# Graph attention, linear attention and experts on one core: counts in four groups, early score rows, scaled gate, split last product

## The chip, the cores and the metric

One core of a Trainium2 chip runs the whole kernel in one launch. The time is the device time of a launch in microseconds (us); the number given is the median of several runs. The engines are TensorE (PE), VectorE (DVE), ScalarE (ACT), GpSimd (POOL) and SyncE (SP); each works through its own list of instructions in order, and they wait for each other at semaphores.

## The reference

For 625 nodes of 768 features and 20625 edges (src, dst, sorted by dst):

```
xn = layernorm(x)
x1 = relu(xn @ W_ah + b_ah)
for i in 0..2:                     # graph attention, 4 heads of 192
    h = x1 @ W_i                   # heads
    e = leaky_relu((h*a_src).sum(-1)[src] + (h*a_dst).sum(-1)[dst])
    p = exp(e - segment_max(e, dst));  alpha = p / segment_sum(p, dst)[dst]
    xs_i = relu(segment_sum(alpha * h[src], dst) + b_i)
g = relu(concat(xs) @ W_out + b_out)
q, k, v = xn @ w_qkv               # 12 heads, linear attention
x = x + g + mix(q, k, v) @ w_proj + b_proj
y = layernorm(x)                   # per row
y = global_layernorm(y + channel_attention(y) @ W2 + b2)
gate = softmax(mean(y @ r_w + r_b));   i1, i2 = top_2(gate)
m = sum over i1, i2 of gate_i * (gelu(y @ fc_i + b) @ proj_i + b)
out = x + global_layernorm(m + y)
```

## The kernel before

The edges are turned into a 625 x 625 matrix of counts (how many edges lead from a src to a dst), so that each head's attention is dense: for a tile of 125 dst nodes, `prob` = exp(score - maximum) * count, and an `agg` step multiplies it with h.

Every large product is made in full precision from rounded parts, `hi` and `lo`: three matmuls (hi x hi, lo x hi, hi x lo) per 128 rows of the contraction. `f_product` (L930) gives features by nodes in 128 x 314 pieces (36 matmuls for 768 rows, 72 for the second expert product), `t_product` (L941) gives nodes by features, 125 x 384 (18 matmuls). A weight piece lands as `w_raw` (SyncE's queue), ScalarE rounds it to `w_hi`, and VectorE makes `w_lo` = w_raw - w_hi. `pump` does this ahead of use.

`plan()` writes one list of steps, and every engine walks through it in the same order: 12 `ah` products, 30 `h` products (layer, pair of heads g, node tile t) with counting work between them, then `mix` products, head maxima, softmax and `agg` steps, `wo`, `proj`, the second attention (`qk`, `v`, `av`, `mT`), `w2`, `gate`, and the experts. Some VectorE and GpSimd work is hung onto steps by tables: `MAX_AFTER` says behind which step the maxima of a head (`head_max`, L1587) are made, `SOFT` places the parts of the softmax.

**Counts.** A one-hot row tile `oh_s` (128 edges x 625 src) and a one-hot window tile `oh_d` (128 edges x dst) are multiplied; their product adds 128 edges to the counts. A dst tile of 125 has two windows (64 and 61), which go to PSUM partitions 0 and 64; windows differ in which edges they take. A chunk is a slot behind a product step: three groups, each of two windows, that is twelve matmuls (L1067). Six chunks per dst tile; a loop (L1084) whose number of passes is computed from the edges, one pass at least, handles the rest, and one matmul pair (L1090) adds the self loops. VectorE makes the one-hots one chunk ahead (`make_chunk`, L1624 and L1631).

**Score rows.** While `h` products run, VectorE sums h with a_src and a_dst (L1770, `asd`). After the last one, a transposition (`asT`, L953 on `asd`) gives rows of all 12 heads, GpSimd stores them (`as_scr`) and loads each row as `as_row` over 128 partitions. `mz` holds per node score and maximum; `mzT` transposes it; `rows` come back from it.

**Gate.** After `w2`, `global_sums` and `mean_and_var` give mean and 1/deviation of z, `gl_rstd` comes from GpSimd, `gl_ready` from VectorE (`ln_scale`, `ln_bias`, L1894 and L1895). Then ScalarE makes y_hi from z (L1433), VectorE y and y_lo, and both split the first expert's first weight piece, which is chosen from `first_raw` by the index of the expert (L1444, L1901).

**Experts.** A loop of four: 12 `c` products of hidden features with gelu on ScalarE (L1480) and VectorE, then 6 `fo` products, which VectorE adds into `y_fm` (L1971). The tail takes statistics again, transposes `y_fm`, scales, adds `x2` and stores five output tiles.

Of the kernel before, what the change touches and what calls it, by code (L numbers as in the profile page):

```python
# [15 lines left out]
ALU = mybir.AluOpType  # L16
# [21 lines left out]
LAST_ORDER = [t for group in LAST_TILES for t in group]  # L38
GELU_C, GELU_A = 0.7978845608028654, 0.044715

WIN = (64, 61)
GROUPS = 3
CHUNKS = 6
SPAN = GROUPS * CHUNKS // 2
ECW = 2 * EP + SPAN

# [3 lines left out]
AHEAD = 3  # L50
WARM_AFTER = (6, 2, 8)
# [5 lines left out]
FIRST_CHUNK = 4  # L57
# [22 lines left out]
def plan():  # L80
# [62 lines left out]
    between = {(half, fo): (lambda: some_count(1)) for half in range(2) for fo in range(KC) if half or fo >= FIRST_CHUNK}  # L143
    def use_banks(*which):
# [4 lines left out]
                (0, 2): lambda: x_step("xnT", 4, where=[6, 7]), (0, 3): lambda: use_banks(0, 1, 2, 3, 6, 7)}  # L149
# [17 lines left out]
    x_step("asT")  # L167
# [18 lines left out]
    ft(1), gt(0, 0, 0), gt(0, 0, 1), gt(0, 0, 2)  # L186
    x_step("mzT", 1)
    agg(2)
# [54 lines left out]
    f_step("v", 4)  # L243
    x_step("av", 4)
    f_step("v", 5)
    for t in range(3):
        x_step("mT", t)
# [6 lines left out]
def pump_at(kind, name, args, n0):  # L254
# [5 lines left out]
    if name == "proj" and args not in ((1, NT - 2), (1, NT - 1)):  # L260
# [12 lines left out]
MAX_AFTER = {("mix", 0, 0): (0,), ("mix", 0, 1): (1,), ("mix", 1, 0): (2,), ("mix", 1, 1): (3,),  # L273
             ("mzT", 0): (4, 5), ("mix", 2, 2): (6,), ("agg", 1): (7,),
             ("wo", 0, 0, 1): (8,), ("wo", 0, 0, 3): (9,), ("agg", 5): (10,), ("wo", 0, 1, 2): (11,)}
AS_ROW_AT = {2: (8, 9), 4: (10, 11)}
# [26 lines left out]
def gnn_block(nc, a, out):  # L303
# [88 lines left out]
    bounds = small("bounds", [5, 3], I32)  # L392
    bsm = small("bsm", [5, 16])
    e_ends = small("e_ends", [EP, 2])
    row_t = small("row_t", [12, N])
# [27 lines left out]
    as_row = take("as_row", [128, 2, N])  # L423
# [5 lines left out]
    junk = take("junk", [125, 2, N], BF16)  # L429
    junk_a = at("junk_a", [128, TP], BF16, FCB)  # L430
# [7 lines left out]
    e_lo5 = take("e_lo5", [5, 2, 2, EP])  # L438
    assert 4 * N * 2 <= span([EP, 2, 256]) * 2 + span([5, 2, 2, EP])
    e_col = take("e_col", [128, 2, 2, ECW])  # L440
    iota = take("iota", [128, N], F16)
    iota_d = take("iota_d", [128, 2 * NT, 64], F16)
    iota_e = take("iota_e", [5, 2, EP])
    oh2_d = take("oh2_d", [128, 4, 64], F16)
# [3 lines left out]
    x_tm = take("x_tm", [125, NT, D])  # L448
    h_st = take("h_st", [125, 3, 2, GC + 1])
    junk1 = take("junk1", [125, 4, GC], BF16)  # L450
    oh_s = take("oh_s", [128, 4 * GROUPS, N], F16)
    oh_d = take("oh_d", [128, 4 * GROUPS, 64], F16)
    count_ds = take("count_ds", [128, N])
# [31 lines left out]
    with ctx:  # L485
# [13 lines left out]
        pads, e_col_set, chunk_tile, chunk_used = sem("pads"), sem("e_col_set"), sem("chunk_tile"), sem("chunk_used")  # L499
# [9 lines left out]
        y_split = sem("y_split")  # L509
# [27 lines left out]
        y_hi_ready = sem("y_hi_ready")  # L537
        y_fm_ready, z_set, y_pad = sem("y_fm_ready"), sem("z_set"), sem("y_pad")
        gate_in, gate_rows, gate_mm, gate_e_in, gate_e, gate_ready = (sem("gate_in"), sem("gate_rows"), sem("gate_mm"), sem("gate_e_in"),
# [8 lines left out]
                                                                  sem("lnw_set"), sem("x2_biased"))  # L548
        zw_ready, mean_set, tile_summed, out_ready, o_left = (sem("zw_ready"), sem("mean_set"), sem("tile_summed"),
# [84 lines left out]
        def _(sp):  # L634
# [45 lines left out]

            for i, t in enumerate(LAST_ORDER):
                sp.wait_ge(out_ready, i + 1)
                sp.dma_start(out[TT * t:TT * t + 112, :], x2[0:112, t, :]).then_inc(o_left, 16)
            sp.wait_ge(o_left, 32 * NT)

        @block.gpsimd
        def _(pool):
# [9 lines left out]
            pool.memset(e_col[:, :, :, EP:ECW], float(NO_EDGE)).then_inc(e_col_set, 1)  # L697
            pool.iota(iota_e[:, :, :], pattern=[[0, 2], [1, EP]], base=0, channel_multiplier=0, allow_small_or_imprecise_dtypes=True)
            pool.iota(bsm[:, 0:2], pattern=[[WIN[0], 2]], base=0, channel_multiplier=TT, allow_small_or_imprecise_dtypes=True)
            pool.iota(bsm[:, 2:4], pattern=[[WIN[1], 2]], base=WIN[0], channel_multiplier=TT,  # L700
                      allow_small_or_imprecise_dtypes=True).then_inc(consts, 1)
            pool.iota(iota[:, :], pattern=[[1, N]], base=0, channel_multiplier=0, allow_small_or_imprecise_dtypes=True)
            pool.iota(iota_d[:, :, :], pattern=[[TT, NT], [WIN[0], 2], [1, 64]], base=0, channel_multiplier=0,
# [39 lines left out]

            pool.wait_ge(pads, 2)
# [10 lines left out]

            def load_as_row(j):
                if j >= 2:
                    pool.wait_ge(head_maxed, NT * (j - 1))
                pool.dma_start(as_row[:, j % 2, :], as_scr[j:j + 1, :].to_broadcast([128, N])).then_inc(asrow_loaded[j % 2], 16)
# [31 lines left out]
            def store_mz(layer):  # L791
                wait_freed(pool, ("mzT", layer))
                pool.dma_start(mz_scr[layer], row_t[0:2 * GH, :]).then_inc(row_stored, 16)
                pool.wait_ge(row_stored, 16 * (layer + 2))
# [1229 lines left out]
```

## Time and profile before

| | us |
|---|---|
| runs (3) | median 1243.4, from 1243.08 to 1244.96 |
| the profiled execution | 1241.7 |
| its span in the trace | 1239.8 |
| TensorE's mean granted clock, share of full | 0.986 |
| TensorE busy in the span | 1189.1 |
| VectorE busy | 752.0 |
| ScalarE busy | 492.3 |
| GpSimd busy | 163.3 |

Busy times are sums over the span of one execution; an engine can be busy and still be waited for by none. The stages in the trace, in us from the span's start: layer norm and `ah` to 64.4, `h` with counts to 201, score rows, mix and attention heads to about 496, `wo`, `proj` and `qk` to 622, second attention to 675, `w2` to 707.6, gate to 735.4, experts to 1224.9, tail to 1239.8.

### The profile page before, as it was taken

The numbers are of one execution on the slowest core, as the hardware profiler recorded it, in microseconds if no ns is written. First come the engines' busy times: TensorE is split into PE (matmuls) and PEld (weight loads), VectorE is DVE, ScalarE is ACT, GpSimd is POOL, SyncE is SP. The second block draws the span as 40 slices with busy tenths as digits, with TensorE's granted clock in tenths as the row PEclk, the third lists the DMA queues.
The fourth block names the chain that finished last, engine by engine and source line by source line (L and its number), as shares of the span: only waits on it lengthen the run. The fifth ranks groups of instructions, "written<-read, shape, count | busy, mean of one in ns | idle before, by whom it ended". The sixth has DMA issues, their size and how long they took to land.

```text
span 1239.8 us, 20133 instructions
## 1 busy us (share of the span) xinstructions
PE 1189.1 (96%) x7847; PEld 1150.7 (93%) x7847; DVE 752.0 (61%) x1538; ACT 492.3 (40%) x761; POOL 163.3 (13%) x240
## 2 busy tenths in 40 slices
PE   7999999898999999999998889999999999999997
PEld 7887878898999999999997889999999999999996
DVE  6889884987697746375332577624652465236743
ACT  5421223267836746122123067413641364136510
POOL 3022322633211201013002010100000000000000
PEclk9999999899999999999999989999999999999998
DMA  6324434654642523632223352222222222222211
GB/s 158 115 72 120 104 86 126 184 166 103 135 124 75 134 63 110 174 97 83 77 71 130 103 140 84 70 77 77 77 77 77 77 77 77 77 70 71 70 33 62
DMA packets 142411, 121.06 MB, mean 98 GB/s; under 512 B 12208, under 2 KB 133172, under 8 KB 142322
## 3 DMA queue, kind: packets, MB, share of 16 engines
q1 hardware_dynamic: 125980, 79.60, 22.6%
q0 software_dynamic: 16016, 39.86, 12.1%
q8 instruction: 62, 1.02, 0.3%
q10 hardware_dynamic: 326, 0.37, 0.2%
q14 instruction: 27, 0.22, 0.1%
HBM read 106.74 MB, written 12.93 MB: 97 GB/s over the span
## 4 chain that ended last, share of the span: by engine, by line
PE 76%; DVE 10%; ACT 3%; DMA 3%; issue 3%; POOL 2%; DVEq 1%; SPq 0%; ACTq 0%; POOLq 0%
PE ps L930 48%; PE ps L941 18%; PE ps L1033 6%; PE ps L1067 1%; DVE w_lo L1510 1%; DVE oh_s L1631 1%; DVE junk L1587 1%; DMA o_scr<-o_fm 1%; DVE prob L1568 1%; PE ps L953 1%; DVE junk L1770 1%; PE ps L1127 1%; DMA as_row<-as_scr 1%; DVE stats L1527 0%; DMA rows<-mz_scr 0%
## 5 line engine op out<-in xcount | busy, mean ns | idle before, releaser
L930 PE MATMUL ps<-f_hi,w_hi 128*128 128x314 f32 x1008 | 246.1, 314 | 8.6 <-DVE w_lo L1901 5.8
L930 PE MATMUL ps<-f_hi,w_lo 128*128 128x314 f32 x1008 | 241.8, 310 | 0.0
L930 PE MATMUL ps<-f_lo,w_hi 128*128 128x314 f32 x1008 | 241.6, 309 | 0.0
L1510 DVE TENSOR_TENSOR w_lo<-w_raw,w_hi 128x768 fp32r<-128x768 f32 x185 | 177.9, 987 | 35.2 <-ACT w_hi L1253 34.8
L941 PE MATMUL ps<-w_hi,f_hi 128*125 128x384 f32 x540 | 186.0, 344 | 2.8 <-issue 1.6
L930 PEld LDWEIGHTS ps<-f_hi,w_hi 128*128 128x128 f32 x1008 | 174.7, 192 | 12.3 <-issue 10.0
L941 PE MATMUL ps<-w_lo,f_hi 128*125 128x384 f32 x540 | 182.3, 338 | 0.0
L941 PE MATMUL ps<-w_hi,f_lo 128*125 128x384 f32 x540 | 182.2, 337 | 0.0
L930 PEld LDWEIGHTS ps<-f_lo,w_hi 128*128 128x128 f32 x1008 | 174.1, 192 | 0.0
L930 PEld LDWEIGHTS ps<-f_hi,w_lo 128*128 128x128 f32 x1008 | 173.3, 191 | 0.0
L1463 ACT ACTIVATE w_hi<-w_raw 128x768 fp32r<-128x768 f32 x90 | 73.6, 840 | 167.8 <-PE ps L930 167.8
L930 PE MATMUL ps<-hid_lo,w_hi 128*128 128x314 f32 x576 | 131.2, 309 | 0.0
L930 PE MATMUL ps<-hid_hi,w_hi 128*128 128x314 f32 x576 | 130.9, 308 | 0.0
L930 PE MATMUL ps<-hid_hi,w_lo 128*128 128x314 f32 x576 | 130.6, 308 | 0.0
L1971 DVE SCALAR_TENSOR_TENSOR y_fm<-ps,gate_col,y_fm 128x626 f32<-128x626 f32 x24 | 20.9, 870 | 154.0 <-PE ps L930 154.0
L941 PEld LDWEIGHTS ps<-w_hi,f_hi 128*125 128x125 f32 x540 | 100.0, 185 | 9.9 <-issue 8.0
L1253 ACT ACTIVATE w_hi<-w_raw 128x768 fp32r<-128x768 f32 x95 | 75.6, 837 | 71.6 <-PE ps L941 54.5
L1033 PE MATMUL ps<-h_tm,prob 125*125 125x193 f32 x600 | 103.2, 333 | 0.2 <-DVE prob L1577 0.2
L1033 PEld LDWEIGHTS ps<-h_tm,prob 125*125 125x125 f32 x600 | 100.7, 192 | 1.0 <-DVE prob L1577 0.7
L941 PEld LDWEIGHTS ps<-w_lo,f_hi 128*125 128x125 f32 x540 | 100.1, 185 | 0.0
L941 PEld LDWEIGHTS ps<-w_hi,f_lo 128*125 128x125 f32 x540 | 100.0, 185 | 0.0
L930 PEld LDWEIGHTS ps<-hid_hi,w_lo 128*128 128x128 f32 x576 | 96.9, 190 | 0.0
(257 smaller groups left out, 1527.2 us busy)
## 6 DMA issues: line engine op xcount, KB each, us to landing
w_raw<-in_L_ffn_proj_w_dram SPq DMA_DIRECT2D x48, 384.0 KB, 3.4
w_raw<-in_L_ffn_fc_w_dram SPq DMA_DIRECT2D x47, 384.0 KB, 3.7
w_raw<-in_L_ffn_W_w_dram SPq DMA_DIRECT2D x24, 384.0 KB, 4.1
rows<-mz_scr POOLq DMA_DIRECT2D x24, 312.5 KB, 5.5
w_raw<-in_L_gnn_W_dram SPq DMA_DIRECT2D x18, 384.0 KB, 3.9
w_raw<-in_L_mix_w_qkv_dram SPq DMA_DIRECT2D x18, 384.0 KB, 6.8
w_raw<-in_L_gnn_W_out_dram SPq DMA_DIRECT2D x18, 384.0 KB, 4.5
h_scr<-h_st POOLq DMA_DIRECT2D x30, 188.5 KB, 5.2
```

The source lines that it names most:

```text
L930: ins = pe.matmul(ps[:, b + o:b + o + HT], w, x[:, k, c0:c0 + HT], start=(k == 0 and i == 0), stop=(k == nk - 1 and i == 2))
L941: ins = pe.matmul(ps[0:TT, b:b + 384], x, w, start=(k == 0 and i == 0), stop=(k == KC - 1 and i == 2))
L953: ins = pe.transpose(ps[0:m, b + 12 + TT * t:b + 12 + TT * t + TT], src(t), ident[0:TT, 0:TT])
L1033: ins = pe.matmul(ps[0:TT, AGG + 256 * d:AGG + 256 * d + GC + 1], prob[:, i, TT * d:TT * d + TT], h_tm[:, j % 2, i, :], start=(i == 0 and ...
L1067: ins = pe.matmul(ps[64 * d:64 * d + WIN[d], b + c0:b + c0 + w], oh_d[:, od + GROUPS * d, 0:WIN[d]], oh_s[:, o + d, c0:c0 + w], start=(c = ...
L1127: ins = pe.matmul(ps[:, b + 128 * hp:b + 128 * hp + 128], q_tm[:, t, 128 * hp:128 * hp + 128], k_tm[:, t, 128 * hp:128 * hp + 128], start= ...
L1253: act.activation(w_hi[:, n % RING, :], w_raw[:, n % RAW, :], ACT.Copy).then_inc(w_hi_ready, 1)
L1463: act.activation(w_hi[:, k % RING, :], w_raw[:, k % RAW, :], ACT.Copy).then_inc(w_hi_ready, 1)
L1510: return dve.tensor_tensor(w_lo[:, n_slot, :], w_raw[:, n_raw, :], w_hi[:, n_slot, :].bitcast(F32), ALU.subtract)
L1568: dve.scalar_tensor_tensor(out=prob[:, i, :], in0=rows[0:TT, j % 2, 1, :], scalar=n_as02[:, i, j:j + 1], in1=prob[:, i, :], op0=ALU.add, o ...
L1587: dve.tensor_tensor_reduce(out=junk[:, (NT * j + d) % 2, :], in0=mask[:, d, :], in1=as_row[0:TT, j % 2, :], scale=1.0, scalar=NEG, op0=ALU ...
L1971: dve.scalar_tensor_tensor(out=v, in0=halves(1024 * p), scalar=gate_col[:, bass.ds(it, 1)], in1=v, op0=ALU.mult, op1=ALU.add).then_inc(fre ...
```

## The change

1. **Counts.** Four windows per dst tile (32, 32, 32, 29) at PSUM partitions 0, 32, 64, 96; edges in units of 128 of a sorted list, nine rounds per dst tile in five chunks (2, 2, 2, 2, 1), each round eight matmuls, one loop pass of a round of its own. Chunks are made two ahead in a ring of four rounds; in every other round the fourth row tile comes from ScalarE (Square, then Relu of 1 - x). `oh_d` of a dst tile is made at once. The number of passes is one for all tiles (a new short step `trips`). The first chunk moves to a slot behind the second half of `ah`; the last `ah` relu split stands ahead of the weight split there.
2. **Score rows.** `asT` in two: heads 0 to 3 behind h(1,0,1), stored and rows 0 and 1 loaded during the `h` products; the others at the old place. `MAX_AFTER`: head 4 to mix(1,1), head 7 to mix(3,2). `agg(2)` before `mzT(1)`.
3. **Attention.** The stores to `o_scr` go from ScalarE's queue instead of GpSimd's; `mT` 0 and 1 before and behind `av` 4.
4. **Gate.** z times the norm's weight is split in hi and lo during `w2` (ScalarE `f0_hi`, VectorE `zw_lo`). Mean and deviation enter by a scale and a bias of the c products' readers: a pad column N of f0 carries the bias part, and each c product has one more small ScalarE operation (`mix_t`). The first weight piece is split in two halves; y itself (`y_rows`) is made later; 4 + 5 matmuls of 128 columns (`WARM`) stand ahead of the first product.
5. **Tail.** The last product is made one column half after the other; mean3 comes from ScalarE; output tile 4 in two halves.

```diff
-WIN = (64, 61)
-GROUPS = 3
-CHUNKS = 6
-SPAN = GROUPS * CHUNKS // 2
+UNITS = 2 * EP
+NW = 4
+WIN = (32, 32, 32, 29)
+SPAN = 9
+CHUNKS = (SPAN + 1) // 2
+OH_RING = 4
+LOOK = 2
+WARM = (4, 5)
...
+                if (layer, g, t) == (1, 0, 1):
+                    x_step("asT", 0)
...
-MAX_AFTER = {("mix", 0, 0): (0,), ("mix", 0, 1): (1,), ("mix", 1, 0): (2,), ("mix", 1, 1): (3,),
-             ("mzT", 0): (4, 5), ("mix", 2, 2): (6,), ("agg", 1): (7,),
+MAX_AFTER = {("mix", 0, 0): (0,), ("mix", 0, 1): (1,), ("mix", 1, 0): (2,), ("mix", 1, 1): (3, 4),
+             ("mzT", 0): (5,), ("mix", 2, 2): (6,), ("mix", 3, 2): (7,),
...
+                    for r in ROUNDS[c]:
+                        n = SPAN * j + r
+                        pe.wait_ge(round_made, n + 1)
+                        if r % 2 == 0:
+                            pe.wait_ge(round_made_act, CHUNKS * j + c + 1)
                         for c0, w in ((0, 512), (512, N - 512)):
-                            for d in range(2):
-                                ins = pe.matmul(ps[64 * d:64 * d + WIN[d], b + c0:b + c0 + w], oh_d[:, od + GROUPS * d, 0:WIN[d]],
-                                                oh_s[:, o + d, c0:c0 + w], start=(c == 0 and i == 0), stop=False,
-                                                skip_group_check=True)
+                            for d in range(NW):
+                                ins = pe.matmul(ps[32 * d:32 * d + WIN[d], b + c0:b + c0 + w], oh_d[:, j % 2, d, r, 0:WIN[d]],
+                                                oh_s[:, NW * (n % OH_RING) + d, c0:c0 + w], start=(r == 0), stop=False,
+                                                skip_group_check=True)
...
+                for r in ROUNDS[c]:
+                    n = SPAN * j + r
+                    if n >= OH_RING:
+                        dve.wait_ge(round_used, n - OH_RING + 1)
+                    for d in range(NW if r % 2 else NW - 1):
+                        ins = dve.tensor_scalar(oh_s[:, NW * (n % OH_RING) + d, :], iota[:, :], e_col[:, 0, bass.ds(first[j][d] + r, 1)],
+                                                None, ALU.is_equal)
+                    ins.then_inc(round_made, 1)
...
-                wait_freed(pool, ("av", hp))
-                pool.dma_start(o_scr[128 * hp:128 * hp + 128, :], o_fm[:, hp % 2, 0:N]).then_inc(o_stored[hp % 2], 16)
...
+                    act.dma_start(o_scr[128 * hp:128 * hp + 128, :], o_fm[:, hp % 2, 0:N]).then_inc(o_stored[hp % 2], 16)
...
+            for gate, n in ((gl_rstd, WARM[0]), (gl_ready, WARM[1])):
+                pe.wait_ge(gate, 1)
+                for _ in range(n):
+                    pe.matmul(ps[:, 0:128], ident[:, :], ident[:, :], start=True, stop=True)
...
+                        act.activation(b, ps[:, 1024 * p + 825:1024 * p + 826], ACT.Identity, bias=fcb[:, bass.ds(QC * it + c, 1)],
+                                       scale=gl[:, 18:19]).then_inc(g_b, 1)
...
+                    if (it, fo) == (3, KC - 1):
+                        f_product(1024 * p, slots, QC, hid_hi, hid_lo, halves=((2, 0),)).then_inc(last_half, 1)
+                        f_product(1024 * p, slots, QC, hid_hi, hid_lo, halves=((512, TP - HT),)).then_inc(filled[2 * p], 1)
```

What this does to the lists of instructions, at three places. First TensorE in a counting chunk behind an `ah` product; before, one group of the three of a chunk and the start of the second:

```order
L930 MATMUL ps<-f_hi,w_lo 128x314
L1067 MATMUL ps<-oh_s,oh_d 64x512
L1067 MATMUL ps<-oh_s,oh_d 61x512
L1067 MATMUL ps<-oh_s,oh_d 64x113
L1067 MATMUL ps<-oh_s,oh_d 61x113
L1067 MATMUL ps<-oh_s,oh_d 64x512
```

after, the first round of a chunk and the start of the second:

```order
L957 MATMUL ps<-f_hi,w_lo 128x314
L1103 MATMUL ps<-oh_s,oh_d 32x512 x3
L1103 MATMUL ps<-oh_s,oh_d 29x512
L1103 MATMUL ps<-oh_s,oh_d 32x113 x3
L1103 MATMUL ps<-oh_s,oh_d 29x113
L1103 MATMUL ps<-oh_s,oh_d 32x512 x3
L1103 MATMUL ps<-oh_s,oh_d 29x512
```

A pair of windows has become four, and a round of four windows stands where a group of two stood. Next the loop for what is left of a dst tile, on TensorE as well. Before:

```order
L1084 MATMUL ps<-oh_s,oh_d 64x512
L1084 MATMUL ps<-oh_s,oh_d 61x512
L1084 MATMUL ps<-oh_s,oh_d 64x113
L1084 MATMUL ps<-oh_s,oh_d 61x113
L1081 REGISTER_ALU
L1084 MATMUL ps<-oh_s,oh_d 64x512
L1084 MATMUL ps<-oh_s,oh_d 61x512
L1084 MATMUL ps<-oh_s,oh_d 64x113
L1084 MATMUL ps<-oh_s,oh_d 61x113
L1079 REGISTER_ALU
L1079 COMPARE_AND_BRANCH
L1090 MATMUL ps<-wide 125x512
```

after:

```order
L1117 MATMUL ps<-oh_s,oh_d 32x512 x3
L1117 MATMUL ps<-oh_s,oh_d 29x512
L1117 MATMUL ps<-oh_s,oh_d 32x113 x3
L1117 MATMUL ps<-oh_s,oh_d 29x113
L1113 REGISTER_ALU
L1113 COMPARE_AND_BRANCH
L1123 MATMUL ps<-wide 125x512
L1123 MATMUL ps<-wide 125x113
```

The register load at the loop's head is gone and the pass holds four windows once in place of two windows twice. Then VectorE at the gate, from `ln_scale` to the split of the first weight piece. Before:

```order
L1894 TENSOR_SCALAR ln_scale<-bias_col,gl 128x6
L1895 SCALAR_TENSOR_TENSOR ln_bias<-ln_scale,gl,bias_col 128x6
L1872 TENSOR_SCALAR y_fm<-z_fm,ln_scale,ln_bias 128x625
L1876 TENSOR_TENSOR f_lo<-y_fm,f_hi 128x625
L1899 TENSOR_LOAD gate_idx
L1899 ISA x2
L1901 ISA
L1901 TENSOR_TENSOR w_lo<-first_raw,w_hi 128x768
L1904 TENSOR_SCALAR gate_row<-gate_row 1x8
```

after:

```order
L2007 TENSOR_SCALAR ln_scale<-bias_col,gl 128x6
L2008 SCALAR_TENSOR_TENSOR ln_bias<-ln_scale,gl,bias_col 128x6
L2010 COPY gl<-gl 128x1
L2011 TENSOR_TENSOR gl<-gl 128x1
L2013 TENSOR_LOAD gate_idx
L2013 ISA x2
L2014 TENSOR_SCALAR z_mean_w<-ln_bias,gl 128x6
L2015 CAST f_hi<-z_mean_w 128x6
L2016 TENSOR_TENSOR f_lo<-z_mean_w,f_hi 128x6
L2020 ISA
L2020 TENSOR_TENSOR w_lo<-first_raw,w_hi 128x384
L2020 ISA
L2020 TENSOR_TENSOR w_lo<-first_raw,w_hi 128x384
```

The pass over y and its split no longer stand ahead of the weight piece; five small operations on gl and on the pad column do, and the split is in two parts.

## Rows read from the trace of the kernel before

**Rows 1.** Stretches of the span: us; busy PE, PEld, DVE, ACT, POOL; clock; DMA

```profile
64.40:201.00 136.60, 130.05 (x882) 109.17 (x883) 113.27 (x477) 31.92 (x54) 35.85 (x32) 1.00 0.38 100
201.00:335.00 134.00, 125.73 (x803) 122.77 (x804) 105.82 (x194) 79.23 (x142) 51.41 (x80) 0.96 0.58 151
707.60:735.40 27.80, 19.81 (x150) 18.97 (x149) 18.05 (x48) 13.88 (x19) 4.39 (x10) 0.82 0.43 115
735.40:1224.90 489.50, 489.50 (x3351) 489.50 (x3351) 248.97 (x332) 196.94 (x280) 4.71 (x3) 1.00 0.25 72
```

**Rows 2.** Waits from 64 to 201 us: total us, times, longest

```profile
PE ps L1067 <- DVE oh_s L1631: 3.8, 7, 0.8
DVE junk L1770 <- ACT h_st L1363: 20.2, 17, 3.7
```

**Rows 3.** Timeline around the first h product: start, us, engine, [idle before it, releaser]

```profile
64.22 0.62 DVE L1624 TENSOR_TENSOR oh_d<-iota_d,e_col 128x192 f16<-128x192 f16 x2
64.40 0.41 PE L941 MATMUL ps<-w_hi,f_hi 128*125 128x384 f32 x1 [1.64 <-issue]
...
68.28 1.00 PE L1067 MATMUL ps<-oh_s,oh_d 128*64 128x512 f16 x12
...
69.21 0.44 PE L941 MATMUL ps<-w_hi,f_hi 128*125 128x384 f32 x1
```

**Rows 4.** Groups of VectorE's instructions, 64.4 to 201 us: busy, mean ns, idle before

```profile
L1631 DVE TENSOR_SCALAR oh_s<-iota,e_col 128x625 f16<-128x625 f16 x138 | 44.3, 392 | 0.0
...
L1624 DVE TENSOR_TENSOR oh_d<-iota_d,e_col 128x192 f16<-128x192 f16 x46 | 14.3, 351 | 3.0 <-issue 3.0
```

**Rows 5.** Timeline, three waits between 201 and 335 us

```profile
212.31 0.81 DVE L1587 CUSTOM_DVE_ANT_0 junk<-mask,as_row 125x625 bf16<-125x625 bf16 x1 [6.46 <-DMA as_row<-as_scr]
...
236.11 1.20 PE L953 MATMUL ps<-ident,mz 125*8 125x125 f32 x5 [2.91 <-DVE mz L1597]
...
292.40 1.29 PE L953 MATMUL ps<-ident,g_tm 125*128 125x125 f32 x10 [4.00 <-DVE t_fm L1785]
```

**Rows 6.** Two stretches at half clock, columns as in rows 1

```profile
235.70:242.40 6.70, 5.99 (x23) 5.30 (x24) 6.60 (x13) 1.53 (x2) 2.93 (x7) 0.50 0.58 186
710.20:720.30 10.10, 4.27 (x27) 4.10 (x28) 8.32 (x23) 6.00 (x9) 0.57 (x1) 0.50 0.43 118
```

**Rows 7.** Timeline, second attention: stores of o_scr and the wait for m_tm

```profile
657.07 0.69 ACT L1428 ACTIVATE o_fm<-ps 128x626 f32<-128x626 f32 x1 [2.18 <-DMA o_scr<-o_fm]
...
658.42 1.09 POOL L876 DMA_DIRECT2D m_tm<-o_scr  x2 [2.69 <-DMA o_scr<-o_fm]
...
659.50 0.58 POOL L868 DMA_DIRECT2D o_scr<-o_fm  x1
...
672.00 0.83 PE L947 MATMUL ps<-ident,m_tm 125*128 125x125 f32 x6 [1.70 <-DMA m_tm<-o_scr]
```

**Rows 8.** Timeline at the gate, up to the reading of the first expert product

```profile
713.63 0.91 ACT L1433 ACTIVATE f_hi<-z_fm,ln_bias,ln_scale 128x625 fp32r<-128x625 f32 x1 [23.31 <-DVE ln_bias L1895]
...
715.56 0.96 DVE L1901 TENSOR_TENSOR w_lo<-first_raw,w_hi 128x768 fp32r<-128x768 f32 x1
...
716.87 0.86 PE L930 MATMUL ps<-f_hi,w_hi 128*128 128x314 f32 x2 [5.79 <-DVE w_lo L1901]
...
724.54 0.46 PE L930 MATMUL ps<-f_hi,w_hi 128*128 128x314 f32 x2
...
733.77 0.78 ACT L1480 ACTIVATE gel_x<-ps,fcb 128x626 f32<-128x626 f32 x1 [1.14 <-DVE gl L1923]
```

**Rows 9.** Timeline in the experts, where the c products give way to fo

```profile
788.05 1.69 DVE L1955 SCALAR_TENSOR_TENSOR hid_lo<-gel_u,hid_hi 128x626 fp32r<-128x626 f32 x2
...
793.70 0.87 DVE L1971 SCALAR_TENSOR_TENSOR y_fm<-ps,gate_col,y_fm 128x626 f32<-128x626 f32 x1 [3.08 <-PE ps L930]
```

**Rows 10.** Timeline at the tail: the last product's reader and the sums behind it

```profile
1224.99 0.87 DVE L1971 SCALAR_TENSOR_TENSOR y_fm<-ps,gate_col,y_fm 128x626 f32<-128x626 f32 x1 [7.52 <-PE ps L930]
...
1227.97 0.38 PE L987 MATMUL ps<-gl,ones 128*128 128x2 f32 x2 [0.25 <-DVE gl L1546]
```

More of the change, by code:

```diff
@@ L140, in some_count @@
                 x_step("countT", *a)
-    between = {(half, fo): (lambda: some_count(1)) for half in range(2) for fo in range(KC) if half or fo >= FIRST_CHUNK}
+    between = {(half, fo): (lambda: some_count(1)) for half in range(2) for fo in range(KC) if half}
     def use_banks(*which):
@@ L243, in plan @@
     f_step("v", 4)
+    x_step("mT", 0)
     x_step("av", 4)
+    x_step("mT", 1)
     f_step("v", 5)
-    for t in range(3):
-        x_step("mT", t)
+    x_step("mT", 2)
     x_step("av", 5)
@@ L391, in gnn_block @@
     pb = small("pb", [128, 2 * KC])
[L392 to L395, printed above, removed]
+    bounds = small("bounds", [NW * NT, 1], I32)
+    trips_i = small("trips_i", [1, 1], I32)
+    bsm = small("bsm", [NW * NT, 8])
+    tile_of = small("tile_of", [NW * NT, 2])
+    e_ends = small("e_ends", [EP, 2, 2])
+    row_t = small("row_t", [2 * GH, N])
     relu_t = small("relu_t", [128, 2, TP])
@@ L809, in _ @@
             store_y(0)
+            pool.wait_ge(row_stored, 32)
             load_as_row(4)
@@ L1048, in _ @@
                     for w in range(2):
-                        ins = pe.matmul(ps[0:5, b + 96 * w:b + 96 * w + EP], e_ends[0:EP, w:w + 1].to_broadcast([EP, 5]),
-                                        ident[0:EP, 0:EP], start=True, stop=True)
+                        for h in range(2):
+                            o = b + 96 * (2 * w + h)
+                            ins = pe.matmul(ps[0:NW * NT, o:o + EP], e_ends[0:EP, w, h:h + 1].to_broadcast([EP, NW * NT]),
+                                            ident[0:EP, 0:EP], start=True, stop=True)
                     ins.then_inc(filled[b // 512], 1)
+                elif name == "trips":
+                    pe.wait_ge(spans_ready, 1)
+                    pe.transpose(ps[0:1, b:b + NW * NT], bsm[:, 7:8], ident[0:NW * NT, 0:NW * NT]).then_inc(filled[b // 512], 1)
                 elif name == "biasT":
@@ L1326, in _ @@
                     normalize(3, x_tm, x_tm)
-                if name == "count":
+                if name == "chunk":
+                    m = CHUNKS * args[0] + args[1] + LOOK
+                    if m < CHUNKS * NT:
+                        make_last(m)
+                elif name == "count":
                     j, = args
+                    if j == 0:
+                        pump(n0)
                     wait_filled(act, job)
@@ new lines, in make_chunk @@
+                    if j == 0:
+                        first.append([])
+                        for d in range(NW):
+                            load_first(0, d)
+                    if j >= 2:
+                        dve.wait_ge(round_used, SPAN * (j - 1))
+                    for d in range(NW):
+                        dve.tensor_tensor(oh_d[:, j % 2, d, :, :], iota_d[:, NW * j + d:NW * j + d + 1, :].broadcast_to([128, SPAN, 32]),
+                                          e_col[:, 1, bass.ds(first[j][d], SPAN)].to_broadcast([128, SPAN, 32]), ALU.is_equal)
@@ L1724, in _ @@
+                            ins.then_inc(oh_ready[j], 1)
+                    n = CHUNKS * j + c + LOOK
+                    if n < CHUNKS * NT and (j, c) != (0, CHUNKS - 1):
                         make_chunk(n)
@@ L1852, in _ @@
                     ins = dve.bn_stats(stats[:, 2 * fo + half, :], z_fm[:, fo, c0:c1])
+                    if (fo, half) not in ((0, 0), (KC - 1, 1)):
+                        zw_lo(*((fo - 1, half) if fo else (KC - 1, 0)))
                     if half:
```

416 lines of the change are left out of this document (246 added, 170 removed).

## The prediction

> **What bounds the kernel now.** I read the view by stretch first. From 735.40 to 1224.90 us TensorE is busy for all 489.50 us at full clock, so the experts take what their matmuls take, and nothing the change does around them can shorten them [rows 1]. The time to be won lies elsewhere. From 64.40 to 201.00 us TensorE is busy 130.05 of 136.60 us, but not only with the products that the result needs: between them stand the counting matmuls. VectorE is busy 113.27 us there, 83%. From 201.00 to 335.00 us TensorE is busy 125.73 of 134.00, and from 707.60 to 735.40 (the gate) 19.81 of 27.80, at a mean clock of 0.82 [rows 1].
>
> The view of waits says who is late in the counting stretch: TensorE stood 3.8 us in seven pieces for VectorE's one-hot rows, while VectorE itself stood 20.2 us for ScalarE's copy of an h product, which follows TensorE [rows 2]. So TensorE sets the pace, and VectorE has about a sixth of its time in reserve. The timeline gives the price of a counting slot: its twelve matmuls begin at 68.28 and the next product at 69.21, so 0.93 us [rows 3]. Of these, three groups of 625 columns at one column per cycle of 2.4 GHz are 3 x 0.26 = 0.78 us; the other 0.15 us is the passage to and from the small matmuls. Were the two windows of a group worked one after the other, the slot would need 1.56 us, so the two column halves of the array do work side by side. The grouped lines give VectorE's prices: one row tile of one-hots 44.3/138 = 0.32 us, one window tile 14.3/46 = 0.31 us, and 3.0 us of idle time put down to "issue" ahead of the latter, where registers are loaded [rows 4].
>
> **Counts (the large term).** Before: 90 groups in 30 slots and 10 groups in five loop passes, 100 in all. After: 45 rounds in 25 slots and 5 in the loops, 50 in all; a loop pass holds one round in place of two groups. No trace here shows four column groups. If they work side by side as two do, a round is 0.26 us. Bounds: 0.26 below, and 4 x 0.26 = 1.04 above (one after the other). I take 0.26, since it is the behaviour of the row nearest in form [rows 3]. Matmuls: -50 x 0.26 = -13.0. Five slots fewer: -5 x 0.15 = -0.8. Of the 3.8 us of waits for one-hots about two thirds go with a second chunk of lead: -2.5 [rows 2]. The last relu split now stands ahead of a weight split and a chunk's one-hots; at 64.40 TensorE had waited 1.64 us at this place, and VectorE was already at a window tile (64.22) [rows 3]; of the 1.64 I take -0.9. Two more short transposition steps (trips; the first four heads' score rows), their waits, and two more bounds matmuls: +1.0, bounded by 0 and by that 1.64. Sum -16.2, taken as -16.
>
> Can VectorE follow? Row tiles: 180 become 155, as ScalarE makes 25: -25 x 0.32 = -8.0. Window tiles: 60 of 192 elements become 20 of 288, -60 x 0.31 + 20 x 0.47 = -9.2. Register loads: 15 become 21; ten stood ahead of the 3.0 us of idle time, 0.3 each, so +1.8 [rows 4]. That is -15.4 in all, and 113.3 - 15.4 = 97.9 us in a stretch of 136.6 - 16 = 120.6 is 81%, as now. ScalarE's new 50 short operations (31.92 busy of 136.60 [rows 1]) have room. Range of this term: -9 (VectorE late) to -20 (every wait gone).
>
> The Trainium skill, page "TensorE: Matmul & The Clock Gate", section "Part 3: Packing small matmuls", gives a measured speedup of 2.38 for three matmuls of 32 columns of weights packed side by side, which is 79% of the full factor. At that efficiency a round would take an estimated 0.33 us rather than 0.26, and the 50 rounds 3.3 us more: the sum below would end at 1222 instead of 1219. The twelve matmuls in 0.93 us above leave no room for so large a loss with two groups, so the trace speaks for the lower price there.
>
> **Score rows and head maxima.** Now VectorE waits 6.46 us at 212.31 for the first score row; TensorE waits 2.91 at 236.11 for mz and 4.00 at 292.40 for t_fm [rows 5], and it ran 6.70 us at half clock around the first of these, losing half of it, 3.35 [rows 6]. After: rows 0 and 1 are there before the stretch begins, so head maxima can start some 6 us earlier, and head 7's, five tiles of up to 0.81 us each [rows 5] and four small operations, stand behind t_fm. Bounds: 0, and -(2.91 + 3.35 + 4.00) = -10.3. VectorE is busy 105.82 of 134.00 us here [rows 1] in bursts, head 4's maxima (4 us) now stand ahead of the second mix part's work, and the probabilities behind head 7 come 4 us later, so most of the lead is spent again. I take a third: -3.5.
>
> **Attention.** The output copy ends at 657.76, but GpSimd issues its store at 659.50, behind two loads of its own, and TensorE waits 1.70 us at 672.00 for m_tm [rows 7]. Issued by ScalarE the store starts 1.7 us sooner; but mT 0 and 1 now stand earlier too. I take -1.2 (0 to -3.5, the wait twice over). The Trainium skill, page "Trainium Kernel Development and Optimization", section "Key Constraints", says that transfers issued from these engines' queues run on the same 16 DMA engines, so that another issuer saves only issue time; by that rule this part gives nothing and the sum 1220. The row shows the store late by what stands ahead of it in its queue, which is issue time in this sense.
>
> **Gate.** The first expert product starts at 716.87, after 5.79 us idle, when the split of its first weight piece ends; the second starts at 724.54, the clock being half from 710.20 to 720.30 [rows 6, 8]. ScalarE began with a 0.91 us pass over z at 713.63, ahead of its part of the weight piece. After: that pass is gone and the split is by halves, which saves up to 0.9 + 0.5 us; on VectorE five short operations (gl and the pad column) take the place of the pass over y and its split. So the product can start at about 715.7, -1.2. Nine warm matmuls stand in the idle time, so that more of the first 3.4 us run at full clock: half of these, -1.7. And the other splits of y no longer stand between: its later waits, -0.4. Taken -3.3 (-1 to -5). A bound of its own: ScalarE took up the first product's output only at 733.77, having waited for the mixed bias [rows 8]; that is moved ahead, but its loads, five w pieces and six y rows still have to pass VectorE in 12 us.
>
> **Experts.** Each of 48 c products gets a small ScalarE operation and a wait. ScalarE is busy 196.94 of 489.50 [rows 1]. In a block's end, hid_lo is there at 788.05 + 1.69 = 789.74, while the product that uses it ends ahead of 793.70, and its last of twelve steps, of six matmuls of 489.50/3351 = 0.146 us [rows 1], begins 0.9 earlier, near 792.7: 2.9 us to spare [rows 9]. So 0 (to +2, where the cover is gone: four blocks by 0.5).
>
> **Tail.** The last product by halves lets VectorE do half of its last product's work (0.87 us, and its statistics) early, but the mean is waited for only 0.25 us at 1227.97 [rows 10]; ScalarE takes over two short operations behind it. -0.4 (0 to -1). The five output tiles stay one after the other on VectorE.
>
> Sum: -16 - 3.5 - 1.2 - 3.3 + 0 - 0.4 = -24.4. The profiled execution took 1241.7, so 1217.3; the median of the runs, 1243.4, lies 1.7 above it, so **1219**.
>
> **Rivals.**
> - *VectorE becomes the bound in the h stretch.* For it: only a sixth of reserve, a product and its slot together then take 120.6/30 = 4.0 us, which must see up to seven row tiles (2.2 us), four dot sums and a weight split, and register loads whose price I took at 0.3 us; two stalls made up the 3.0 us, so it may be 1.5, and six more loads then cost 7 us more [rows 4]. Against it: the proportions stay as they are. Time: 1219 + 7 = 1226. Chance 0.15.
> - *Four column groups overlap only by twos*, 0.52 a round: the matmul gain of 13.0 is gone: 1232. Chance 0.05.
> - *The four go one after the other* (the case on the other side): 50 x 1.04 = 52 us instead of the present 100 x 0.26 = 26, so +26 in place of -13: 1219 + 39 = 1258. It decides from the round on at which the whole gain of 24.4 is eaten: 0.26 + 24.4/50 = 0.75 us. For it only that no row shows four; against it that two do not. Chance 0.02; 0.03 more for a slower kernel or an unchanged one for a cause I don't see.
> - *More comes than I count*: -20, -7 for the score rows, -5 at the gate, -3.5 and -1: 1207. Chance 0.13, since I took a third of bounds that may fall whole.
>
> **How the numbers follow.** My forecast has 0.62, with a range of its own of 1213 to 1224. Outside 1209 to 1230 lie about half of the case with more gain, the second and third rivals and a little of the first, some 0.18 together. A change of 0.2% (2.5 us) is about what a measurement of this kernel can tell. All cases but the column groups in sequence and part of the unseen ones are faster: 0.95; same 0.02; slower 0.03.
>
> **What the profile after would show.** A slot's two rounds in about 0.67 us from first matmul to next product (1.2 would be pairs, 2.2 sequence); the stretch of the h products ending 16 us sooner; VectorE's wait for ScalarE's h copy still near a sixth of it, not gone, and waits of TensorE for one-hots below 2 us; VectorE's wait at the first head maximum gone and the t_fm wait under 1 us; the first expert product near 715.7 on the old scale, and the experts' stretch still 489.5 us. I am wrong if rounds take over 0.4 us, or if TensorE waits for one-hots or h copies by more than 5 us.

## The result, and the profile after

The changed kernel takes 1234.68 us (median of 5 runs, 1233.26 to 1237.92); the kernel before, with further runs beside it, 1243.4 (1242.35 to 1244.96). The ratio is 0.9934, 95% interval 0.9921 to 0.9948: faster by 0.66%, 8.7 us. The forecast was 24.4 us and 1219, with a range from 1209 to 1230. The direction was right; the size was a third of what was forecast, and the time lies outside the range.

The profiled execution took 1233.26 us, with a span of 1231.4, 8.4 us shorter than the 1239.8 before. Where they went is read from four points in both traces: the transposition of asd behind the last h product, the first `wo` product, the sums behind `w2`, and those behind the last expert product.

| stretch of the span | before | after | measured | forecast |
|---|---|---|---|---|
| start to the last asT | 200.98 | 187.89 | -13.1 | -16 |
| to the first wo product | 133.28 | 143.25 | **+10.0** | -3.5 |
| to the sums behind w2 | 373.31 | 372.64 | -0.7 | -1.2 |
| to the sums behind the experts | 517.15 | 513.10 | -4.1 | -3.3 |
| to the end | 15.1 | 14.5 | -0.6 | -0.4 |

The view by stretch of the changed kernel (us; busy PE, PEld, DVE, ACT, POOL; clock; DMA) answers to [rows 1, 6]:

```profile
60.53:187.89 127.36, 120.39 (x901) 105.45 (x900) 99.06 (x423) 59.33 (x93) 40.66 (x35) 0.97 0.41 109
187.89:331.14 143.25, 124.19 (x799) 121.86 (x800) 105.13 (x192) 79.18 (x142) 45.61 (x77) 0.95 0.52 136
313.50:323.70 10.20, 4.61 (x19) 4.26 (x20) 6.07 (x10) 9.03 (x17) 0.00 (x0) 0.50 0.87 198
```

In the second stretch TensorE has about as much to do as before (busy 124.2 us against 125.7) and is idle for 19 us of it. A further 10.2 us run at half clock; TensorE is busy for 4.6 us of these. The view of waits over the whole span names the waits:

```profile
PE ps L980 <- ACT g_tm L1495: 7.3, 1, 7.3
PE ps L1117 <- DVE oh_d L1837: 7.0, 4, 3.6
PE ps L957 <- DVE t_fm L1907: 4.4, 1, 4.4
...
PE ps L1060 <- DVE prob L1669: 3.0, 4, 1.3
PE ps L980 <- ACT k_fm L1472: 2.7, 1, 2.7
```

The first two did not stand in the forecast; the third stood there only as lead that is spent. The counting slot, on which its largest term rested, is as forecast, in the timeline of the changed kernel:

```profile
68.40 0.72 PE L1103 MATMUL ps<-oh_s,oh_d 128*32 128x512 f16 x16
...
69.06 0.44 PE L968 MATMUL ps<-w_hi,f_hi 128*125 128x384 f32 x1
...
80.39 0.45 PE L1103 MATMUL ps<-oh_s,oh_d 128*32 128x512 f16 x8
80.78 0.44 PE L968 MATMUL ps<-w_hi,f_hi 128*125 128x384 f32 x1
```

Sixteen matmuls, two rounds of four windows, fill 0.66 us, where twelve took 0.93 [rows 3]. The fifth chunk of a tile has one round and fills 0.39, so the second round costs 0.27 us. Four column groups work side by side.

**The first missed wait: rows that come back late.** The timeline around the second mzT, with the idle time ahead of an instruction and its releaser in brackets:

```profile
288.33 0.70 PE L980 MATMUL ps<-ident,mz 125*8 125x125 f32 x5
...
299.77 0.67 ACT L1458 ACTIVATE row_t<-ps 8x625 f32<-8x625 f32 x1
...
300.73 0.55 POOL L825 DMA_DIRECT2D mz_scr<-row_t  x1 [27.47 <-ACT row_t L1458]
...
312.55 0.82 ACT L1325 ACTIVATE prob<-rows,n_as 125x625 f32<-125x625 f32 x1 [9.87 <-DMA rows<-mz_scr]
...
316.41 1.27 PE L980 MATMUL ps<-ident,g_tm 125*128 125x125 f32 x5 [7.31 <-ACT g_tm L1495]
```

With mzT(1) behind agg(2), its transposition is later by the aggregate itself, and ScalarE's copy of it stands behind g_tm copies and the next head's softmax, 11.4 us after it. GpSimd has waited 27.47 us to store it, the loads of head 4's rows follow the store, ScalarE waits 9.87 us for them, and the g_tm copies that TensorE needs stand behind that wait on ScalarE's list.

**The second: the loop's one-hots.** Around the loop pass of a dst tile:

```profile
78.23 1.56 DVE L1720 TENSOR_TENSOR oh_d<-iota_d,e_col 128x288 f16<-128x288 f16 x4
79.71 2.13 DVE L1727 TENSOR_SCALAR oh_s<-iota,e_col 128x625 f16<-128x625 f16 x7
...
82.88 0.37 DVE L1836 TENSOR_SCALAR oh_s<-iota,e_col 128x625 f16<-128x625 f16 x1
...
84.74 0.45 PE L1117 MATMUL ps<-oh_s,oh_d 128*32 128x512 f16 x8 [0.52 <-DVE oh_d L1837]
```

Two chunks ahead means that the next tile's first chunk, the dearest one, is made one slot before the loop's tiles, from 78.23 to 81.8. The loop's begin only at 82.88, behind the sums of an h product. Here that costs 0.52 us; the longest of the four is 3.6.

**At the gate**, against [rows 8]:

```profile
708.41 4.18 PE L1210 MATMUL ps<-ident 128*128 128x128 f32 x18 [1.19 <-POOL gl L909]
...
710.20 0.94 ACT L1533 ACTIVATE w_hi<-first_raw 128x384 fp32r x2 [5.09 <-DVE gate_idx L2006]
...
711.29 1.03 DVE L2020 TENSOR_TENSOR w_lo<-first_raw,w_hi 128x384 fp32r<-128x384 f32 x2
```

The first half of the piece is split by 711.8, the first product starts at 712.24, 8.46 us behind the sums instead of 9.30, and takes 5.6 us instead of 7.7. From the second product on, what is left of the -4.1 is 1.1 us.

### The profile page after: what moved, and what is told of

Same layout as the page of the kernel before. It is cut to its first block, busy times and chain, and to the rows that moved or that the text cites. A ratio compares the mean times of both kernels' runs of the same rounds, so it can differ in the third digit from the quotient of the medians.

```text
span 1231.4 us, 20269 instructions
## 1 busy us (share of the span) xinstructions
PE 1174.2 (95%) x7875; PEld 1144.5 (93%) x7875; DVE 735.4 (60%) x1490; ACT 553.8 (45%) x866; POOL 162.7 (13%) x236
## 4 chain that ended last, share of the span: by engine, by line
PE 80%; DVE 7%; issue 5%; ACT 4%; DMA 2%; POOL 2%; DVEq 0%; SPq 0%; ACTq 0%; POOLq 0%
PE ps L957 51%; PE ps L968 20%; PE ps L1060 5%; PE ps L980 1%; PE ps L1103 1%; DVE w_lo L1602 1%; DVE junk L1679 1%; DVE prob L1660 1%; DMA rows<-mz_scr 1%; PE ps L1161 1%; ACT w_hi L1306 1%; DVE oh_s L1727 1%; DMA as_row<-as_scr 1%; DVE stats L1619 0%; ACT prob L1325 0%
## 5 line engine op out<-in xcount | busy, mean ns | idle before, releaser
L957 PE MATMUL ps<-hid_lo,w_hi 128*128 128x314 f32 x576 | 133.0, 309 | 0.0
```

Source lines behind the costliest of these rows:

```text
L957: ins = pe.matmul(ps[:, b + o:b + o + HT], w, x[:, k, c0:c0 + HT], start=(k == 0 and i == 0), stop=(k == nk - 1 and i == 2))
```

## The experiments

Each ratio is that of the kernel named to the kernel before, from its own runs on one chip; times of different groups of runs are compared by ratio. The stages come from one trace each, and one trace can differ from another by 2 or 3 us in a stretch whose code is the same (run eight shows it).

**One: mzT(1) ahead of agg(2) again.**

```diff
+    x_step("mzT", 1)
     agg(2)
-    x_step("mzT", 1)
```

> The changed kernel with one thing undone: mzT(1) stands ahead of agg(2) again, head 7's maxima stay behind mix(3,2). In the changed kernel TensorE waits 7.31 us at 316.41 for g_tm, behind rows that come back from memory late: ScalarE copies row_t only at 299.77, though its transposition ran at 288.33. Theory A (the place of mzT(1) holds the round trip of head 4's rows back): row_t is copied some 10 us sooner, the 7.3 us wait falls under 1 us, and the time falls by 5 to 8 us, to about 1228. Rival B (VectorE is late since head 7's maxima moved): the wait goes to mz instead, since mz would be made after the transposition is due, 3 to 5 us appear there and the time falls by 3 us at most.

Measured: 0.983 (0.981 to 0.9851), 1222.67 us: the exchange alone is worth 12 us, more than theory A said. The stretch from asT to the first wo product fell from 143.25 to 134.6 us, the span from 1231.4 to 1221.6. The second mzT and the copy of it:

```profile
282.00 1.20 PE L980 MATMUL ps<-ident,mz 125*8 125x125 f32 x5 [3.19 <-DVE mz L1689]
287.99 0.67 ACT L1458 ACTIVATE row_t<-ps 8x625 f32<-8x625 f32 x1
```

row_t is copied at 287.99 instead of 299.77, and the g_tm wait is gone. Rival B's wait is there too, 3.2 us for mz, but smaller than what went. All that the stretch lost is idle time. TensorE was busy for 124.15 us of it, as before (124.19), and its waits fell from 20.6 to 11.9 us: 7.3 went at g_tm, 2.7 at prob, 2.2 at k_fm and 1.4 at t_fm, while 3.2 came at mz and 1.7 at a t_fm wait ahead of the edited place. The clock gave nothing in this trace: two other stretches, of 6.8 and 3.4 us around the waits for t_fm and mz, now ran at half clock. The spans of the two traces differ by 9.8 us, the medians by 12; the intervals of the two ratios allow 9 to 17.

**Two: the same, and head 7's maxima behind agg(1) again.** `("mix", 3, 2): (7,)` becomes `("agg", 1): (7,)`.

> mzT(1) ahead of agg(2) and head 7's maxima behind agg(1), both as before the change; head 4 and the early score rows as changed. Theory A: as the run with mzT(1) alone for the 7.3 us, but the old wait for t_fm at the g_tm transpositions, 4.0 us before the change, comes back; time 1230. Rival B: with head 7 back nothing waits for mz, and this run is faster than the one with mzT(1) alone, by 2 us or more; 1227.

Measured: 0.9825 (0.9804 to 0.9846), 1221.96 us, not told apart from run one by its times. No mz wait is left, as Rival B said, and the wait for t_fm at the g_tm transpositions is 2.2 us, not the 4.0 of Theory A. The trace's stretch is 3.5 us shorter (131.1), but 1.8 us of that is the wait for t_fm near 224, ahead of the moved maxima, which was 6.1 us in run one and 4.2 here.

**Three: head 4's maxima behind mzT(0) again.** `("mix", 1, 1): (3, 4)` becomes `(3,)` and `("mzT", 0): (5,)` becomes `(4, 5)`.

> Only head 4's maxima put back behind mzT(0). Theory A: their 3.7 us and the 1.68 us that VectorE waits for their score row stand ahead of a weight split and of t_fm, for which TensorE waits 4.42 us at 225.08; that wait falls under 1 us and the time by 3 to 5 us, to about 1231. Rival B: the second mix part is late for its own reasons (mix factors of GpSimd), the wait stays over 3 us, and the time stays within 1 us of the changed kernel's.

Measured: 0.9925 (0.9908 to 0.9943), 1233.53 us; neither theory held. The wait at the third mix part goes as A said, and most of it comes back at the next wait for t_fm, 1.8 us before, 3.8 now:

```profile
PE ps L980 <- ACT g_tm L1495: 6.8, 1, 6.8
PE ps L980 <- DVE t_fm L1907: 3.8, 1, 3.8
...
PE ps L957 <- DVE t_fm L1907: 0.4, 1, 0.4
```

The 4.4 us wait looked like a loss of 4.4 us and was worth about one, within what the intervals leave open. In this trace the clock was at half for 13.7 us around the g_tm wait, where it was for 10.2 in the changed kernel.

**Four: the loop's one-hots one slot sooner.**

```diff
-                    if c == CHUNKS - 1:
+                    if c == CHUNKS - 2:
                         with dve.Fori(0, trips) as q:
```

> Only one thing changed against the changed kernel: VectorE makes the one-hots of a dst tile's loop pass one slot sooner, ahead of the next tile's first chunk instead of behind it. Theory A: TensorE's waits in the loop, 7.0 us in 4 pieces, come from the order on VectorE (four window tiles and seven row tiles of the next dst tile, 3.6 us, stand ahead of the loop's); they fall under 1.5 us and the time by 4 to 6 us, to about 1229.5. Rival B: VectorE is simply full over the stretch; the same sum of waits comes back at the chunks (over 4 us there) and the time falls by less than 2 us.

Measured: 0.9877 (0.986 to 0.9895), 1227.48 us. The last asT comes at 179.4 instead of 187.9, and TensorE's waits from 30 to 190 us are these, with none at the rounds or the loop but for a trifle:

```profile
PE ps L980 <- DVE asd L1892: 1.4, 1, 1.4
PE ps L968 <- issue: 1.2, 1, 1.2
PE ps L1103 <- issue: 0.2, 1, 0.2
```

VectorE was not full; it was in the wrong order. Rival B is out.

**Five: mzT(1), head 7 and the loop together** (the edits of two and four).

> mzT(1) ahead of agg(2), head 7 behind agg(1), and the loop's one-hots one slot sooner, together. If the two causes are separate, their gains add: 12.7 and 7.2 us off the changed kernel's 1234.7 give 1214.8. If they share a wait (a stretch that begins sooner meets VectorE's or the queues' lateness sooner), less than the sum comes: over 1218.

Measured: 0.9762 (0.9745 to 0.9778), 1212.89 us. The gains add: the ratios of runs two and four together give 0.9768.

**Six: head 4 put back too** (the edits of two, three and four).

> As the run before it, and head 4's maxima behind mzT(0) too, so that the whole schedule of head maxima is the old one and of part 2 of the change only the early score rows are left. Theory: the wait of 4.2 us for t_fm in front of the third mix part goes, as it did with head 4 alone (4.4 to 0.4), but most of it came back there as a wait for t_fm at the g_tm transpositions; 1 to 3 us faster than the run with head 4 as changed, 1213. Rival: with the other two undone nothing comes back, and all 4.2 us are won, 1210.5.

Measured: 0.9751 (0.9731 to 0.9772), **1211.5 us**, the fastest version found: 2.5% under the kernel before, where the changed kernel is 0.7% under it. The difference to run five lies inside the intervals. Its stretch from asT to wo takes 130.4 us, 2.9 less than before the change, and its waits there are close to those of before:

```profile
PE ps L980 <- DVE t_fm L1907: 4.2, 1, 4.2
PE ps L1060 <- DVE prob L1669: 1.7, 3, 1.0
```

**Seven: the early score rows undone as well.** asT(0) stands ahead of asT(1) behind the last h product, with its store and loads.

> As the run before it, but the first four heads' score rows made, stored and loaded behind the last h product again, as before the change, in two stores. Theory (the early rows are worth what TensorE waited for mz before the change, 2.91 us, and the half clock behind it, 3.4): 5 to 7 us slower than with early rows, and waits for mz of about 3 us at the first mzT come back. Rival (the lead is spent again, as forecast with a third of the bound): 2 to 4 us slower.

Measured: 0.9762 (0.9746 to 0.9778), 1213.0 us, not told apart from run six by its times. In the trace the stretch is 131.6 us against 130.4 with early rows; the six traces with early rows and this schedule lie between 129.9 and 130.8. So they are worth some 1.3 us in this arrangement (1.9 up to the first wo product), less than either theory said, and mz is waited for by only 0.2 us without them. Why the 2.9 us wait for mz [rows 5] stays away here was not tried.

**Eight: the changed kernel without warm matmuls.** `WARM = (4, 5)` becomes `(0, 0)`.

> The changed kernel without its nine matmuls of 128 columns ahead of the first expert product. With them the clock was full again from 712.83, half a microsecond behind the product's start at 712.24. Theory: without them the first product runs at half clock for its first microseconds, and 1 to 3 us are lost, all in the stretch from the last w2 product to the second expert product. Rival: the clock comes back just as early, since TensorE's 24 and 12 small matmuls stand there anyway, and the time is the same within 0.5 us.

Measured: 0.9945 (0.9928 to 0.9961), 1236.55 us, not told apart by its times. In the trace the clock is half until 719.63, 4.2 us into the first product, instead of 0.6; the product takes 7.2 us instead of 5.6, and the way from the sums behind w2 to those behind the experts 514.66 instead of 513.10, 1.6 us. The thirteen other traces with warm matmuls lie between 512.4 and 513.6 there, so the first theory holds by the traces. The product starts 8.43 us behind the sums here and 8.46 with them, so they do not delay it.

The same trace warns of small differences between traces. Its stretch from asT to the first wo product, which this edit doesn't touch, took 145.7 us instead of 143.25: around the same 7.3 us wait the clock stayed at half for another 3.4 us behind 323.70, where the changed kernel's trace was at full clock again:

```profile
323.70:327.10 3.40, 3.40 (x14) 3.40 (x13) 2.39 (x4) 3.37 (x6) 0.00 (x0) 0.50 0.64 137
```

**Nine: one chunk ahead, loop's one-hots sooner** (six, with `LOOK = 1`).

> The kernel with the old schedule of maxima, mzT(1) first and the loop's one-hots sooner (1211.5), with one-hots made one chunk ahead instead of two. Forecast had two thirds of the 3.8 us of waits for one-hots go with the second chunk of lead. If that is right, 2 to 4 us are lost, as waits at the rounds. Rival: with fewer one-hots to make VectorE keeps up with one chunk of lead too, and the time stays within 1 us: then the old waits went for lack of work and the longer lead only brought the late loop.

Measured: 0.9821 (0.9806 to 0.9836), 1220.58 us, about 9 us lost, more than either theory said. The waits from 30 to 190 us:

```profile
PE ps L1103 <- DVE oh_s L1726: 7.5, 8, 2.8
```

**Ten: all row tiles from VectorE** (six, without ScalarE's 25).

> The same base (1211.5), with all 180 row tiles made by VectorE and none by ScalarE. It adds 25 x 0.32 = 8 us to VectorE. Theory (VectorE has a sixth of its time in reserve, its waits for h copies were 28 us in the changed kernel): TensorE's waits grow by 2 us at most, and so does the time. Rival (VectorE is nearly the bound in the h stretch, the rival that the forecast named): over 4 us are lost, 1216 or more.

Measured: 0.9777 (0.9762 to 0.9792), 1213.87 us, some 3 us lost, though the intervals still overlap; the last asT comes at 182.4 us instead of 178.9. Between the theories, nearer the first: VectorE is not the bound, but 8 us of its work cost 3.5.

**Eleven: head 7's maxima right behind head 6's** (six, with `("mix", 2, 2): (6, 7)`).

> The same base (1211.5), with head 7's maxima made right behind head 6's, at mix(2,2), instead of behind agg(1). Theory: the wait of 4.2 us for t_fm, which head 7's maxima (3.65 us) hold up, falls under 1 us, with the 3.4 us of half clock behind it, and the probabilities of agg(1) have enough lead: 3 to 6 us faster, 1207. Rival: the 3.65 us come back as waits of TensorE for the probabilities of agg(0) and agg(1), and the time is the same within 1 us.

Measured: 0.9778 (0.9764 to 0.9791), 1214.65 us, slower by 3 us, with intervals that still overlap; the stretch takes 133.0 us against 130.4. The t_fm wait fell from 4.2 to 0.4, and more came back at the aggregates, where the rival put it:

```profile
PE ps L1060 <- DVE prob L1669: 6.5, 4, 5.2
```

**Twelve: the o_scr stores on GpSimd's queue again** (six, with the old issuer).

> The same base (1211.5), with the stores to o_scr issued by GpSimd again, mT steps at their new places. Theory (queue order): the stores start some 1.7 us later behind GpSimd's loads, the mT steps and av(4) wait for them, and 1 to 3 us are lost between the second attention's start and w2. Rival (the issuer makes no difference, all queues feed the same engines of the DMA): within 0.5 us.

Measured: 0.9772 (0.9757 to 0.9787), 1213.2 us, which the intervals don't separate. The wait for m_tm does:

```profile
PE ps L976 <- DMA m_tm<-o_scr: 3.8, 2, 3.1
```

It is 1.3 us in run six's trace with ScalarE as issuer, and from 1.0 to 2.7 in all fourteen traces that have ScalarE as issuer. So between 1 and 3 us of this wait hang on whose queue the stores stand in, through what stands ahead of them there. In the stretch from the first wo product to the sums behind w2 (373.6 us here, 371.8 in run six) it is no more than traces differ by themselves, 370.5 to 373.3.

**Thirteen: as six, with the loop's one-hots at their late place.**

> The old schedule of maxima and mzT(1) first (of part 2 only the early score rows), the loop's one-hots at their place in the changed kernel, two chunks ahead. If the causes add, it is 1211.5 plus the 8.6 us that the loop's place moved the last asT: 1219.5, which would be the forecast; if the late loop hides other waits, 1217.

Measured: 0.9835 (0.9817 to 0.9854), 1221.0 us, near the 1219.5 that the sum of the causes gives.

**Fourteen: that, with one chunk of lead.**

> As that run, with one-hots one chunk ahead instead of two. The run with one chunk of lead and the loop's one-hots sooner lost 9 us, 7.5 of them waits at the rounds. Theory (the second chunk of lead costs the loop what it gives to the rounds; with one chunk the loop's one-hots stand ahead of the next tile's 3.6 us): waits at the loop under 1.5 us, waits at the rounds 4 to 8 us, in all the same time within 2 us as with two chunks ahead and the loop late. Rival (VectorE is too slow for one chunk of lead wherever the loop stands): 3 us or more slower than that run.

Measured: 0.9841 (0.9823 to 0.9859), 1220.78 us: the same as with two. The waits of 30 to 190 us:

```profile
PE ps L1103 <- DVE oh_s L1726: 6.3, 7, 2.0
...
PE ps L1117 <- DVE oh_d L1836: 0.9, 2, 0.7
```

So the four arrangements are: one chunk ahead, loop late 0.9841 or early 0.9821; two ahead, late 0.9835 or early 0.9751. A longer lead alone wins nothing, and the loop's place alone little; together 9 to 11 us.

## Why the prediction was wrong

**The step that failed** is the term for score rows and head maxima, -3.5 with 0 as its upper bound, measured +10.0. The bounds were made from the waits that the change could remove, and no bound was made for one that it could bring. The exchange of agg(2) and mzT(1) was never costed, though part 2 of the change names it. Its effect is the chain shown above: a transposition moved behind an aggregate, a copy behind a softmax, a store, loads, and a wait of 7.3 us, with smaller waits for prob and k_fm around it. Run one gives 12 us back for it: with that one step put back the changed kernel is at 1222.7, inside the range. The forecast also took half of the 6.70 us at half clock [rows 6] as lost; TensorE was busy for 5.99 of them, so 3.0 and not 3.35 could come back.

**Counts:** forecast -16, measured -13.1. The disputed number, a round in 0.26 us, was right, and so were the slots, 0.66 us against 0.67. The missed part is what stands ahead of the loop's one-hots when chunks are made two ahead: 7.0 us of waits where 0.7 were. Without them it is -21.6 (run four), past the -20 that "every wait gone" allowed: the waits for one-hots went whole and not by two thirds. They had also been larger than the 3.8 us that the forecast started from. In the kernel before, one of the five slots with such waits reads:

```profile
118.33 1.05 PE L1067 MATMUL ps<-oh_s,oh_d 128*64 128x512 f16 x8 [0.50 <-DVE oh_s L1631]
120.05 0.46 PE L1067 MATMUL ps<-oh_s,oh_d 128*64 128x512 f16 x4 [0.67 <-DVE oh_s L1631]
120.44 0.44 PE L941 MATMUL ps<-w_hi,f_hi 128*125 128x384 f32 x1
```

From the last matmul of the product ahead (117.49) to the next product it takes 2.95 us, against 1.20 in a slot without waits: 1.75 us lost where the brackets show 1.17. Over the five slots that is about 7.1 us, where the view of waits shows 4.5 (3.8 and 0.7). The slots themselves gave 14.3 us against the 13.8 forecast, and with the 7.1 that is nearly the whole -21.6, so that the 1.0 us booked for the new short steps and the 0.9 for the relu split are too small to be told from it. The reason given for -2.5, the second chunk of lead, was wrong by itself: runs thirteen and fourteen show no difference between one and two.

**VectorE as the bound of the h stretch**, the first rival, named the right engine and the wrong reason. Its share fell to 78% (99.06 of 127.36 us), and it waited longer for h copies than the 20.2 us of before [rows 2]; its longest wait in the changed kernel from 60 to 188 us:

```profile
DVE junk L1892 <- ACT h_st L1451: 28.1, 18, 4.9
```

Its order, not its load, held TensorE up. The forecast had named waits of over 5 us for one-hots as a sign of being wrong, and 7.0 us came. That ScalarE's share of the row tiles was needed by 3 us (run ten) says that the reserve is not free either.

**Attention**, forecast -1.2: all between the first wo product and the sums behind w2 came to -0.7, which is within what traces differ by themselves. The wait for m_tm, 1.7 us before [rows 7], is 1.7 in the changed kernel as well. Run twelve shows that the store's queue matters as forecast, but only against the new places of mT, which by the same run cost about what it gave. **The gate** was right in direction and near in size, -4.1 against -3.3, with 1.6 for the warm matmuls against the 1.7 taken; the start came 0.8 sooner (forecast 1.2), the first product was 2.1 shorter, warm matmuls included, and 1.1 came behind it, for which no run looked for the cause. **The experts** were costed at nothing for 48 small ScalarE operations, and none shows: TensorE has no idle time in the changed kernel from the second product to the sums behind the experts (499.04 us, 500.18 before). **The tail** was -0.6 against -0.4.

A round of four windows cost 0.27 us, near the 0.26 that its 625 columns take at 2.4 GHz. The Trainium skill, page "TensorE: Matmul & The Clock Gate", section "Part 3: Packing small matmuls", gives a measured speedup of 2.38 for three packed column tiles; the 0.33 us a round that the prediction estimated from it does not show here.

With the stores on GpSimd's queue the wait for m_tm was 3.8 us, and 1.0 to 2.7 on ScalarE's. The Trainium skill, page "Trainium Kernel Development and Optimization", section "Key Constraints", says that issuing from several engines only saves the sequencer's issue time; the traces agree if the time that a store stands behind other issues in its queue is counted as such.

With both causes taken away and the old schedule of maxima (run six) the time is 1211.5, beyond the forecast of 1219: -22.1 to the last asT and -2.9 in the stretch behind it. That this is near the forecast's -3.5 is luck in part: only 1.3 of it goes with the early rows (run seven), the only thing of part 2 that run six keeps, and where the rest comes from stays open.

## What to carry to other kernels

When steps are exchanged in a list that several engines walk through, each engine's work of the step moves, also the small copy on the engine that looks idle; follow the value from there through its store, its loads and its reader before booking the move at nothing. A bound for a moved step needs a loss side: ask what becomes later, not only which wait may go. Before a wait is booked at the size that the view gives it, compare the slot that holds it with one that holds none; here the slots lost half as much again. And when work is made further ahead, look at what it is now made ahead of: a lead of two chunks paid only once the piece that was needed first was also made first.

## What the runs showed of the hardware

Four matmuls with 32-column weights in four column groups ran side by side at full rate: 1250 columns a group in 0.66 us with the passage from and to other shapes, so 0.14 us are left for that at 2.4 GHz, as the 0.15 with two groups [rows 3]. With ScalarE's 50 extra operations in the h stretch (59.33 us busy of 127.36) the trace has no wait of TensorE for them. In a wait of 7.3 us, from 309.1 to 316.41, the clock fell to half at 313.5 and stayed there until 323.7; TensorE was busy for 4.6 of these 10.2 us, so the clock cost about 2.3 us, half of the busy time and not half of the stretch. Around a wait of 4.4 us that ended at 225.08 it was half from 224.7 to 228.1. How long it stayed at half differed between the traces of the changed kernel and of run eight, whose code is the same in this stretch: 10.2 and 13.6 us around the 7.3 us wait, 3.4 and 6.8 us around the other.
